# Maxima ahead of the preceding unit's parts, and score products over 128 rows, in a self-attention loop

**Profile.** One profiled execution on the slowest core, in us unless ns is written; L12 is line 12 of the kernel. 1 busy time (PEld: TensorE's weight loads), 2 busy tenths in 40 slices (PEclk: granted clock), 3 DMA queues, 4 the chain that ended last, 5 costly groups with the idle time before them and its releaser, 6 DMA issues.

```text
span 851.6 us, 14978 instructions
## 1 busy us (share of the span) xinstructions
PE 767.3 (90%) x4637; PEld 629.6 (74%) x4639; DVE 647.7 (76%) x1662; ACT 466.6 (55%) x1065; POOL 344.7 (40%) x329
## 2 busy tenths in 40 slices
PE   4639598999999997779999999999999999999876
PEld 3428386777777775657888888888888888888765
DVE  5985732888888886676897877978879788788665
ACT  2333042777677675246656666666566665766410
POOL 1558154554455543343343414433244333422231
PEclk9858697999999998898999999999999999999988
DMA  8601110000000012101111011110111101020001
GB/s 310 225 26 73 48 63 0 13 15 2 12 12 12 12 50 88 31 18 50 51 51 50 1 49 49 49 49 0 49 49 49 29 20 49 0 99 27 13 1 50
DMA packets 21828, 39.36 MB, mean 46 GB/s; under 512 B 1760, under 2 KB 6368, under 8 KB 21792
## 3 DMA queue, kind: packets, MB, share of 16 engines
q1 hardware_dynamic: 21792, 38.91, 13.3%
HBM read 37.86 MB, written 1.05 MB: 46 GB/s over the span
## 4 chain that ended last, share of the span: by engine, by line
PE 70%; DVE 14%; issue 5%; ACT 4%; POOL 1%; DVEq 0%; POOLq 0%; ACTq 0%
PE bank L1536 19%; PE bank L1538 17%; PE bank L1537 17%; PE bank L1834 6%; PE bank L1662 2%; PE bank L1672 2%; DVE ptl L1376 2%; PE bank L1702 2%; ACT wqh L858 1%; PE bank L1805 1%; PE bank L1687 1%; PE bank L1703 1%; PE bank L1728 1%; ACT px L896 1%; DVE px L1361 1%
## 5 line engine op out<-in xcount | busy, mean ns | idle before, releaser
L896 ACT ACTIVATE px<-px,small 128x512 f32<-128x512 f32 x128 | 91.5, 717 | 122.0 <-DVE small L1361 122.0
L1376 DVE TENSOR_TENSOR ptl<-bank,pth 128x512 fp32r<-128x512 f32 x128 | 82.3, 684 | 8.1 <-ACT pth L902 7.0
L608 POOL TENSOR_TENSOR wol<-stg,woh 128x512 fp32r<-128x512 f32 x32 | 40.5, 1299 | 117.9 <-ACT woh L864 117.9
L1361 DVE CUSTOM_DVE_ANT_0 px<-bank,mk 128x512 f32<-128x512 f32 x128 | 82.8, 683 | 0.9 <-PE bank L1538 0.9
L623 POOL TENSOR_TENSOR small<-small,half 128x4 f32<-128x4 f32 x32 | 36.1, 1129 | 110.8 <-DVE small L1341 110.7
L1536 PE MATMUL bank<-ptl,vh 128*128 128x256 f32 x256 | 74.8, 292 | 3.5 <-issue 1.9
L785 ACT ACTIVATE rowp<-rowp,nrm 128x128 f32<-128x128 f32 (+1 forms) x128 | 57.3, 448 | 31.9 <-DVE nrm L1262 31.8
L1834 PE MATMUL bank<-cst,px 128*128 128x128 f32 x512 | 70.3, 278 | 2.3 <-DVE px L1370 2.2
L1537 PE MATMUL bank<-pth,vl 128*128 128x256 f32 x256 | 72.2, 282 | 0.0
L1538 PE MATMUL bank<-pth,vh 128*128 128x256 f32 x256 | 72.2, 282 | 0.0
L902 ACT ACTIVATE pth<-bank 128x512 fp32r<-128x512 f32 x128 | 69.4, 597 | 2.3 <-PE bank L1834 1.4
(11 more groups left out here) (274 smaller groups left out, 2282.0 us busy)
## 6 DMA issues: line engine op xcount, KB each, us to landing
stg<-in_wqT SPq DMA_DIRECT2D x8, 1024.0 KB, 5.5
stg<-in_woT SPq DMA_DIRECT2D x8, 1024.0 KB, 5.1
waraw<-in_waT SPq DMA_DIRECT2D x1, 3072.0 KB, 15.5
ctxn<-in_ctx SPq DMA_DIRECT2D x2, 1024.0 KB, 14.2
ctr<-in_ctxT SPq DMA_DIRECT2D x8, 256.0 KB, 2.6
wkraw<-in_wkT SPq DMA_DIRECT2D x1, 2048.0 KB, 7.7
wvraw<-in_wvT SPq DMA_DIRECT2D x1, 2048.0 KB, 7.8
m<-in_m0T SPq DMA_DIRECT2D x1, 1024.0 KB, 5.5
```

The lines of the kernel that those rows point to most:

```text
L608: pool.tensor_tensor(wol[:, j, :], stg[:, j, :], woh[:, j, :].bitcast(F32), ALU.subtract)\
L896: act.activation(px[k][:], px[k][:], ACT.Exp, scale=-1.0, bias=xmx[:, k:k + 1], accum_out=xz[:, k:k + 1]).then_inc(s_exp, 1)
L1361: dve.tensor_tensor_reduce(px[k][:], bank[at_bank + q][:], mk[:, q, :], -1.0, 3e38, ALU.add, ALU.min, xmx[:, k:k + 1]).then_inc(s_max, 1)
L1376: dve.tensor_tensor(ptl[:, :, cols], bank[2 + q][:].rearrange("p (k q) -> p k q", q=P), pth[:, :, cols].bitcast(F32), ALU.subtract).then_i ...
```

**Timings so far.**

- median of 3 runs: 854.33 us (853.19 to 855.08)
- span of the profiled execution: 851.6 us
- PE busy: 767.3 us (90%)
- DVE / ACT / POOL busy: 647.7 / 466.6 / 344.7 us
- first and last start of L1702 (64 scores): 139.9 and 327.7 us, 2.98 us a unit
- windows 165 to 330 us, of each 15 us: PE busy 14.3 to 15.0, DVE 11.1 to 14.1, ACT 9.7 to 12.0; granted clock 1.00
- maxima, mean of one: 0.28 us (128 columns), 0.42 us (256 columns)

**Computes.**

```python
q, k, v = jnp.split(hidden_states @ w_attn + b_attn, 3, axis=-1)      # each to (B, S, H, D)
scores = jnp.einsum('bqhd,bkhd->bhqk', q, k) * SCALE
rel = pos[None, :] - pos[:, None]
scores = jnp.where((rel <= 0)[None, None], scores + (slopes[:, None, None] * rel[None])[None], -jnp.inf)
attn = jax.nn.softmax(scores, axis=-1)
out = jnp.einsum('bhqk,bkhd->bqhd', attn, v).reshape(B, S, HIDDEN)
```

**Patch.** On DVE, `maxima(u)` is issued first in its unit, ahead of the row sum, of `two_parts(u - 1)` and of the copy `transposed_out(u - 2)`; since it writes the buffer that `two_parts(u - 2)` read, it waits for those parts. On PE, `scores(u)` is issued ahead of `transpose_probs(u - 2)`. The keys of the two heads now lie in two tiles of 128 rows, each with zeros in the other head's 64 rows; the scores are products over all 128 rows of queries. POOL writes the zeros once, and ACT copies the stacked keys in two halves. The tile of the first head's keys (`kza`) is one buffer, that of the second (`kzb`) two.

```diff
-        kt = [x1("kt0", [P, T * P], F32R), at("kt1", [P, T * P], F32R, base + KEEP + 65536 - 2048)]
+        kza = at("kza", [P, G // 2, B * S2], F32R, base + KEEP)[:, :, (CT - 1) * P:]
+        kzb = [x1("kzb0", [P, T, P], F32R)[:], at("kzb1", [P, T, P], F32R, base + KEEP + 65536 - 2048)[:]]
...
+            pool.wait_ge(gemm_done, T)
+            pool.memset(kza.bitcast(F32), 0.0).then_inc(key_zeros, 1)
             context_low(0, 0)
...
             stack(0)
+            for keys in kzb:
+                pool.memset(keys.bitcast(F32), 0.0).then_inc(key_zeros, 1)
             head_bias(0, 0)
...
                 act.wait_ge(b0_full, n + 1)
-                act.activation((qt, kt)[k][e][:], bank[0][:], ACT.Copy).then_inc(b0_free, 1)
+                if k == 0:
+                    act.activation(qt[e][:], bank[0][:], ACT.Copy).then_inc(b0_free, 1)
+                else:
+                    rows = bank[0][:].rearrange("p (t q) -> p t q", q=P)
+                    act.activation(kza[0:P // 2, :, :], rows[0:P // 2], ACT.Copy)
+                    act.activation(kzb[e][P // 2:, :, :], rows[P // 2:], ACT.Copy).then_inc(b0_free, 1)
...
             copy_stack(0, 0, 0)
+            act.wait_ge(key_zeros, 3)
             copy_stack(1, 1, 0)
...
                         dve.wait_ge(bias_ready, i * 4 + u // 2 + 1)
+                    if not (first and u < 2):
+                        dve.wait_ge(phl_ready, i * 8 + (u - 1))
                     dve.sem_inc(dve_passed, 1)
...
                 for u in range(8):
+                    maxima(u)
                     if u == 6:
                         rows_sum(i, 0)
...
                         transposed_out(i - 1, 6)
-                    maxima(u)
                     if u in (2, 4):
                         key_sum(u // 2 - 1)
...
-                    d = slice(4 * D1 * hd, 4 * D1 * (hd + 1))
                     to = bank[1 + u % 2]
+                    keys = kzb[e] if hd else kza
...
-                    pe.matmul(to[:, 0:P], qt[e][d, b * S:b * S + P], kt[e][d, b * S:b * S + P], start=True, stop=True)
-                    pe.matmul(to[:, P:KQ], qt[e][d, b * S + P:b * S + S], kt[e][d, b * S:b * S + S],
-                              start=True, stop=True).then_inc(sc_done, 1)
+                    pe.matmul(to[:, 0:P], qt[e][:, b * S:b * S + P], keys[:, 2 * b, :], start=True, stop=True)
+                    pe.matmul(to[:, P:KQ].rearrange("p (t q) -> p t q", q=P), qt[e][:, b * S + P:b * S + S],
+                              keys[:, 2 * b:2 * b + 2, :], start=True, stop=True).then_inc(sc_done, 1)
...
                 for u in range(8):
+                    scores(u)
                     if u >= 2:
                         transpose_probs(i, u - 2)
                     elif not first:
                         transpose_probs(i - 1, u + 6)
-                    scores(u)
                     context_half(u // 2, (2, 3) if u % 2 else (0, 1))
```

**Effect.** Change in run time: +2.7%.

The changed kernel takes 876.29 us (873.13 to 877.85) against 854.12 us of the kernel before on the same chip: ratio 1.0268, 95% interval 1.0236 to 1.0299, 22 us slower. The prediction had the direction (863 us, slower) and less than half of the size.

What follows compares the result with a forecast made beforehand. PE was taken to pace the loop at 2.98 us a unit; the 128-row saving, up to 25 us, is given back by DVE's new order, and row sums and keys' rows add 8 to 12 us: 863 us, range 840 to 876.

Steps and rivals of the forecast that it cites:

- The mechanism: DVE, even units: copy behind maxima and parts ends 2.84 us after scores start; PE wants it after 1.94, at most 2.4.
- An odd unit: Loop, units 1, 3, 5, 7: forecast to last 2.6 us, against 2.98 us per unit before.
- An even one: Loop, even units: forecast to last about 3.45 us, with PE's last products needing DVE's later copy.
- The 128-row products: PE, scores: without refills on entering and leaving the 64-row form, 0.3 to 0.4 us less per unit, up to 25 us.
- the longer even unit and the shorter odd one: Loop, pair of units: about 3.45 and 2.6 us, the pair costing what it did, 6.0 us.
- the last term of the sum: DVE, units 2, 6 row sums and unit 2's keys' rows: 1 to 1.5 us per eight units, 8 to 12 in all.
- The other side: DVE catches up in odd units, most of 0.4 us per unit stays saved: about 832 us; chance of faster 0.29.

**Why the prediction was right in direction and wrong in size.**

The main cause, shown by two runs: in even units PE's value products need a copy of the transposed probabilities by DVE, and the change put that copy behind the maxima of the current unit and the parts of the unit before. PE's waits for it rose from 3.0 to 37.0 us. With the maxima alone put back the kernel took 844.3 us, and with the copy alone moved ahead of row sum and parts 855.6 us, against 876.3 us for the change and 854 us before. So the order on DVE costs 32 us, 20.7 of them through the place of the copy; the other 11.3 come with the maxima at the front even when the copy stands right behind them, seen in part as waits of the transposes for the parts. The bodies of the loop say the same (mean of the second to the seventh, eight units each, granted clock 1.00 in all):

| kernel | us a body |
|---|---|
| before | 23.58 |
| after | 27.20 |
| maxima put back | 22.83 |
| copy ahead of row sum and parts | 24.47 |
| scores over 64 rows, both new orders | 28.10 |
| POOL's bias products and stack subtractions cut | 27.03 |

- The mechanism was forecast: copy behind parts behind maxima behind scores, 2.84 us from the start of the scores. Measured in unit 0: 2.83 us (247.46 to 250.29).
- An odd unit was put at 2.6 us; units 1, 3, 5 and 7 take 2.67, 2.30, 2.70 and 3.09. An even one was put at 3.45; units 0, 2, 4 and 6 take 3.73, 3.60, 4.90 and 4.12.
- The 128-row products were to save 0.3 to 0.4 us a unit. With 64 rows and the new order a unit without a wait takes 2.95 us, with 128 rows 2.70, so 0.25 us. It lies at both ends of the scores, as the prediction read it: with 64 rows the first score starts 0.55 us after the four transposes before it (214.26 to 214.81) and the next transposes 0.26 us after the second score (214.98 to 215.24); with 128 rows these take 0.38 (237.17 to 237.55) and 0.18 us (237.69 to 237.87). The Trainium skill, "TensorEngine Tiling (Array Packing)", section "Key Properties", says that changing the tiling mode drains the engine; these gaps agree.
- That the longer even unit and the shorter odd one cost together what they did, 6.0 us: for units 0 and 1 nearly so, 6.40 us against 5.99. After a wait PE also needs longer to the next stage: from the start of the value products 0.35 us (250.43 to 250.78) instead of 0.16.
- **The step that failed is the last term of the sum.** The prediction let each pair of units cost what it had cost before and added "1 to 1.5 us per eight units" for row sums and keys' rows. The eight units measured 3.55 us more (27.11 against 23.56): 0.41 from units 0 and 1, 0.88 from 2 and 3, 1.05 from 4 and 5, 1.21 from 6 and 7. I had taken all pairs as 6.0 us before. Units 2 and 3 have no stack or key transposes at their ends and took 2.51 us each, so the DVE chain there costs more over before than in the pair that I priced. The row sum (0.47 us from its start to that of the parts) adds to the chain of units 2 and 6 in full, and the delay goes on: unit 2's sums push the maxima of unit 3 to 231.54, 1.19 us after its scores began, so that in unit 4 PE waits 0.48 us for the parts, then for the keys' rows, and then 1.03 us for the copy. Two parts that POOL operations lengthen, 1.06 us instead of 0.56 and 1.08 instead of 0.35, stand in that stretch too. Unit 4 alone lasts 4.90 us against 3.56. From 3.55 us a body and 8 bodies one gets 28 us, but the loop measures 23.4: the last body costs only 2.4 us, and the first one is 0.8 us shorter than before (25.74 us against 26.50). Units 0 and 1 of the first body ran in part at a granted clock of 0.50 (1.2 of 2.4 GHz), after PE had been busy for only 1.2 us (before) and 1.5 us (after) of the 4 us from 134 on. The clock was back at 1.00 from 150 us on before and from 146 us on after, and these two units took 9.51 us before and 6.57 us after: this gain goes with the clock, and that the change caused it is not shown.
- The other side, that DVE would catch up in odd units and most of the saving stay: DVE does have time in odd units, but it cannot use it, since maxima wait for scores that PE issues only after the value products. DVE's wait for scores rose from 11.7 to 43.3 us, while its wait for exponentials, which the new order does remove, had been 13.4 us in all.
- The parts got slower too, 79.5 us for 64 units against 66.1, where POOL operations run beside them. The long parts of odd units are not the loss: with POOL's bias products and stack subtractions cut the parts fell to 68.5 us, the kernel only to 873.0 us, and a body from 27.20 to 27.03. In unit 4 a POOL subtraction that was left in lengthens the first part by 0.73 us just ahead of the copy that PE waits for, in six of the eight bodies: up to 4 to 5 us of the 22 by this estimate, not tested. It adds to the wait for the copy; with the maxima put back that wait nearly goes (5.4 us) with POOL's work unchanged.

What is left open: how much of the loss unit 4 owes to POOL, and PE's new order by itself, which was not run. With that order and 64 rows a unit without a wait takes 2.95 us against 2.99 before, so it looks worth little; and with the maxima put back the whole of the rest gained 9.4 us, which the 0.25 us of the 128-row form (up to 16 us over 64 units) covers. Not all of that arrives: with the maxima put back unit 4 takes 4.04 us against 3.58 before. Unit 7's extra 0.4 us, where ScalarE's two key copies (0.59 and 0.60 us) come ahead of its copy of the probabilities and PE waits for the latter, was read from the trace and not tested.

**What to carry to other kernels.**

When an operation moves forward in an engine's program order, list what it now stands ahead of, and ask for each of those who waits for it and whether the moved operation has a wait of its own: a late-starting operation put first holds up everything that could have run during its wait. Price each unit of the loop by its own row of before rather than by a mean, because a fixed chain costs most in the units that were short. A change with a gain (128-row products, 7.6 us here, or 9.4 together with PE's order) and a loss (the order on DVE, 32 us) in one is worth splitting: the gain alone was to be had.

**What the runs showed of the hardware.**

Parts on DVE get slower when POOL works in SBUF beside them. In unit 4 of the changed kernel the first part of 128x384 took 1.08 us instead of 0.35 (342.59 in the last body, without such a neighbour), beside a POOL subtraction of 1.29 us:

```profile
234.62 1.08 DVE L1236 TENSOR_SCALAR phl<-rowp 128x384 f16<-128x384 f32 x1
```

```profile
234.19 1.29 POOL L477 TENSOR_TENSOR ctl<-ctr,cth 128x512 fp32r<-128x512 f32 x1
```

In the run with POOL's bias products and stack subtractions cut, that subtraction (1.29 us from 233.36) still stands beside a first part of 1.36 us (from 233.50), which ends 0.21 us after it, so that the DVE operation looks held for the whole of POOL's. The Trainium skill, "SBUF — State Buffer", section "Who interferes with whom", says that DVE's two-port modes and GpSimd share a pair of ports as an exclusive lock and that issue order decides who waits; these rows agree, POOL's operation having started first (that this part runs in such a mode no run shows). What it costs depends on where it falls: 11 us less of busy DVE time, nearly all in odd units, took 0.17 us off a body of 27.20, while in unit 4 the part of 1.08 us goes with a wait of PE of 1.03 us, the one of 0.35 us with 0.21.
